# Layer 2's maps of a CIN tower: one running clamped sum on VectorE in place of ReLU on ScalarE and lane sums on GpSimd

## Chip, cores and metric

One core of a Trainium2 chip runs the kernel. The metric is device time in microseconds (us), the median of the runs shown. The page, the waits, the timelines and the windows come from one profiled execution.

## The reference

39 embedding tables (16 wide) are looked up for 2048 rows and go through a compressed interaction network (CIN) of three layers with 128 maps each. The second half of the maps of layers 0 and 1 and all maps of layer 2 are summed over the 16 embedding columns (the lanes) and feed an MLP.

```python
x0 = inputs; xk = inputs
for idx, (W, b) in enumerate(params):
    z = jnp.einsum('bhd,bkd,hks->bsd', x0, xk, W) + b[None, :, None]
    z = jax.nn.relu(z)
    if idx != n_layers - 1:
        half = z.shape[1] // 2
        xk = z[:, :half, :]
        direct.append(z[:, half:, :])
    else:
        direct.append(z)
logit = jnp.sum(jnp.concatenate(direct, axis=1), axis=-1)
...
h = jnp.concatenate([z, dense_ctx], axis=1)
h = jnp.maximum(h @ W_top1 + b_top1, 0.0)
h = jnp.maximum(h @ W_top2 + b_top2, 0.0)
y = h @ W_top3
```

## The kernel before

The batch is cut into 16 tiles t of 128 rows (`BT`), the 16 lanes into 4 steps q of 4 lanes (`Q`). A chunk c = 4t + q has 4 x 128 = 512 columns (`CHUNK`); there are 64. The engines run a loop over t = 1 to 14 (TensorE, VectorE, ScalarE; GpSimd and SP shifted by two steps), with the first and last tiles written out.

A chunk is a fixed list of 24 items (`ITEMS`), and every engine walks that list in order: items 0 to 9 are layer 1, items 10, 11 and 13 the last three of layer 2 of the chunk before, items 12 and 14 to 16 layer 0 of the next chunk, items 17 to 23 the first seven (j = 0 to 6) of layer 2. The last chunk (`LAST_ITEMS`) has layer 1, the tail of layer 2, its head and its tail, without layer 0. For an item VectorE multiplies a replicated pair of rows of x0 (`x0rep`, loaded by SP's DMAs once the product before has read it) with the maps of the layer before (`product`, L612; layer 0's rotated rows L592), 128x1024. TensorE contracts the product with the weights and adds up in one of the PSUM banks `ps_z0`, `ps_z1`, `ps_z2` for layers 0 to 2. There are three kinds of item: WHOLE goes to TensorE as f32 (L837). V and G are split: ScalarE rounds the product to `hi` (L729), VectorE (kind V) or GpSimd (kind G) subtracts to get `lo` (L342, for the stacked pair L344 and L345), and TensorE makes passes over both (L879, L853). A chunk has nine items of kind G and six of kind V.

GpSimd also issues the gathers for the tile after next (39 a tile, L481) between its `lo`s. In a step, ahead of its eighth `lo` (item 20), it runs `lane_sums` of the chunk before (L485): it waits for the ReLUs of all three layers, `s_direct0` to `s_direct2`, and adds the halves of `direct` (128 x 2 x 512: slot 0 holds the direct halves of layers 0 and 1, slot 1 layer 2) into `lanesum` (L495, or L499 and L502). For q = 3 the last add (L513) makes `logit`, which SP spills to DRAM.

ScalarE's own order within the head of layer 2 is: `relu_maps` of layer 1 (into `maps2`, which VectorE's item 17 needs), `hi` 17 and 18, the copy and storing of rows of x0, then `relu2` (L720) at item 18, `relu_direct` of layer 1 at item 19, `hi` of 20 and 21, and `relu_maps` of layer 0 (into `maps1`) at item 22. `relu2` reads `ps_z2` of the chunk before, once TensorE has done item 13; TensorE's item 17 starts a new sum in `ps_z2` and waits for `s_direct2`.

After the last chunk: ScalarE and VectorE split the weights of the MLP, whose buffers are those of the CIN, and four blocks of 512 columns run through it.

Of the kernel before, what the change touches and what calls it, by code (L numbers as in the profile page):

```python
# [62 lines left out]
DIRECT1_PLACE = 2  # L63
RELU2_PLACE = 1
MAPS1_PLACE = 5
# [77 lines left out]
def upto(c, k, kinds=ALL):  # L143

    own = count(items_of(c)[:k + 1], kinds)
    return own if isinstance(c, int) and c < 0 else before(c, kinds) + own
# [33 lines left out]
def dlrm_tower(nc, tables, ids, dense_t, ident, w0a, w0b, w1_whole, w2_whole, w_split, cin_bias, wt1, wt1d, bt1,  # L180
               wt2, bt2, wt3, x0rows, logits, out):
    with ExitStack() as ctx:
        def sb(name, shape, dt=F32):
            return ctx.enter_context(nc.sbuf_tensor(name, shape, dt))
# [4 lines left out]
        def sem(name):  # L189
            return ctx.enter_context(nc.semaphore(name))  # L190
# [22 lines left out]
        lo = sb("lo", [P, LOS, 2, CHUNK], F32R)  # L213
        direct = sb("direct", [P, 2, 2, CHUNK])
        lanesum = sb("lanesum", [P, 2, CHUNK // 2])
        logit = sb("logit", [P, 2, P])
# [23 lines left out]
        hidden = x0rep[:, 0:3, :, :].rearrange("p a b n -> p (a b) n")  # L240
        y_sb = direct[0:1, :, :, :].rearrange("p a b n -> p (a b n)")

# [38 lines left out]
        s_direct1 = sem("s_direct1")  # L281
        s_direct2 = sem("s_direct2")
        s_add = sem("s_add")
# [15 lines left out]

        ADDS = 2 * Q  # L300
        block = ctx.enter_context(nc.Block())
# [27 lines left out]
        def product_of(q, c, k):  # L329

            if items_of(c)[k][2] == V:
                return ps_v[:, :, :]
            return prod[:, slot_of(q, c, k, STORED, PRODS), :, :]
# [143 lines left out]
        def _(pool):  # L477
# [7 lines left out]
            def lane_sums(t, q):  # L485

                c, half = Q * t + q, CHUNK // 2
                r = direct[:, q % 2, :, :]
                pool.wait_ge(s_direct0, c + 1)
                pool.wait_ge(s_direct1, c + 1)  # L490
                pool.wait_ge(s_direct2, c + 1)
                done = ADDS * t + (2 * q - 1 if q else 0)
                wait_past(pool, s_add, done)
                if q == 0:
                    pool.tensor_tensor(lanesum[:, :, :], r[:, :, 0:half], r[:, :, half:], ALU.add) \  # L495
                        .then_inc(s_add, 1)
                    pool.wait_ge(s_add, done + 1)
                else:
                    pool.tensor_tensor(lanesum[:, :, :], lanesum[:, :, :], r[:, :, 0:half], ALU.add) \  # L499
                        .then_inc(s_add, 1)  # L500
                    pool.wait_ge(s_add, done + 1)
                    pool.tensor_tensor(lanesum[:, :, :], lanesum[:, :, :], r[:, :, half:], ALU.add) \  # L502
                        .then_inc(s_add, 1)
                    pool.wait_ge(s_add, done + 2)
                pool.sem_inc(s_sum, 1)
                if q == Q - 1:
                    last = isinstance(t, int) and t == BT - 1
                    if last:

                        pool.wait_ge(s_prod, upto(c, at(c, 2, HEAD2 - 1)))  # L510
                    else:
                        wait_past(pool, s_spill, 16 * t)
                    pool.tensor_tensor(all_logits[:, :, P * t:] if last else logit[:, :, :],  # L513
                                       lanesum[:, :, 0:P], lanesum[:, :, P:half], ALU.add).then_inc(s_add, 1)

# [45 lines left out]
        def _(dve):  # L561
# [34 lines left out]
            def product(c, q, k):  # L596
# [12 lines left out]
                if j == 0:  # L609
# [3 lines left out]
                    .then_inc(s_prod, 1)  # L613

            def step(t, q, late):

                c = Q * t + q
                items = items_of(c)
                for k, (layer, j, kind) in enumerate(items):

                    waits = items is LAST_ITEMS and (layer, j) == (2, 0)
                    while late and (late[0][3] <= k or waits or kind == V):
                        ago, q1, k1, _ = late.pop(0)
                        make_lo(dve, nc.vector.tensor_tensor, c - ago, q1, k1, s_lov)
                    product(c, q, k)
                    if kind == V:
                        late.append((0, q, k, k + LAG))
                return [(ago + 1, q1, k1, due - len(items)) for ago, q1, k1, due in late]
# [10 lines left out]
            for j in range(I0):  # L639
                rotate(0, j, product_of(0, -1, j))  # L640
            late = []
            for q in range(Q):
# [11 lines left out]
            def subtract(dst, x, x_hi, done):  # L654
                nc.vector.tensor_tensor(dst, x, x_hi.bitcast(F32), ALU.subtract).then_inc(done, 1)
# [5 lines left out]
            dve.wait_ge(s_mlp_hi, 1)  # L661
            subtract(w1_lo, wt1_sb, w1_hi, s_mlp_lo)
            dve.wait_ge(s_mlp_hi, 2)
            subtract(w2_lo, wt2_sb, w2_hi, s_mlp_lo)
# [16 lines left out]
        def _(act):  # L681
# [33 lines left out]
            def relu_direct(z, layer, rows, parity, done):  # L715

                nc.scalar.activation(direct[rows:rows + HALF, parity, 0, :], z[rows:rows + HALF, :], ACT.Relu,  # L717
                                     bias=cb_sb[rows:rows + HALF, layer:layer + 1]).then_inc(done, 1)

            def relu2(c, parity, contracted):  # L720
                act.wait_ge(s_used, contracted)
                nc.scalar.activation(direct[:, parity, 1, :], ps_z2[:, :], ACT.Relu,  # L722
                                     bias=cb_sb[:, 2:3]).then_inc(s_direct2, 1)

# [7 lines left out]
            def step(t, q):  # L732
# [5 lines left out]
                for k, (layer, j, kind) in enumerate(items):  # L738
# [13 lines left out]
                    if k == head + DIRECT1_PLACE:  # L752
                        relu_direct(ps_z1, 1, 0, q % 2, s_direct1)
                    if k == head + RELU2_PLACE and not first:
                        relu2(c - 1, (q + 1) % 2, upto(c, at(c, 2, I1 - 1)))
                    if k == head + MAPS1_PLACE and more:
# [4 lines left out]

            act.wait_ge(s_cin_w, 16 * CIN_LOADS)
            nc.scalar.activation(w_hi[:, :, :, :], stage, ACT.Copy).then_inc(s_whi, 1)
            spread_first()
# [19 lines left out]
            nc.scalar.activation(w1_hi, wt1_sb, ACT.Copy).then_inc(s_mlp_hi, 1)  # L784
            relu2(end, end % 2, upto(end, len(LAST_ITEMS) - 1))
            nc.scalar.activation(w2_hi, wt2_sb, ACT.Copy).then_inc(s_mlp_hi, 1)
# [4 lines left out]
            def mlp(n):  # L791
# [19 lines left out]
                act.wait_ge(s_y, n + 1)  # L811
                if isinstance(n, int) and n == 0:
                    act.wait_ge(s_sum, CHUNKS)
                nc.scalar.activation(y_sb[0:1, bass.ds(NB * n, NB)], ps_z2[0:1, :], ACT.Copy).then_inc(s_yc, 1)
# [8 lines left out]
        def _(pe):  # L823
# [35 lines left out]
            def contract(c, q, k, counted=True):  # L859
# [4 lines left out]
                if j == 0:  # L864

                    wait_past(pe, (s_direct0, s_direct1, s_direct2)[layer], c + 1 if layer == 0 else c)
                if layer == 0:
# [68 lines left out]
            def mlp(n):  # L936
# [28 lines left out]
                if isinstance(n, int) and n == 0:  # L965
                    pe.wait_ge(s_direct2, CHUNKS)
                for k in range(M2):
# [80 lines left out]
```

## Time and profile before

| | us |
|---|---|
| median of 3 runs (2474.35 to 2482.43) | 2478.19 |
| the profiled execution | 2467.07 |
| its span, first to last instruction | 2465.2 |
| TensorE matmuls busy | 2361.6 (96%) |
| VectorE busy | 2223.7 (90%) |
| GpSimd busy | 2138.6 (87%) |
| ScalarE busy | 1410.4 (57%) |

The busy shares are means over the span. The chain that ended last lies 48% on TensorE, 15% on GpSimd and 10% on VectorE. Matmuls are pipelined, so that starts of matmuls, not their lengths, tell the pace. In a row of the timeline the first number is the start in us from the span's beginning, the second the duration; a bracket holds the engine's idle time before it and what ended it. Merged rows (x2, x3) hold several instructions.

### The profile page before, as it was taken

The numbers are of one execution on the slowest core, as the hardware profiler recorded it, in microseconds if no ns is written. First come the engines' busy times: TensorE is split into PE (matmuls) and PEld (weight loads), VectorE is DVE, ScalarE is ACT, GpSimd is POOL, SyncE is SP. The second block draws the span as 40 slices with busy tenths as digits, with TensorE's granted clock in tenths as the row PEclk, the third lists the DMA queues.
The fourth block names the chain that finished last, engine by engine and source line by source line (L and its number), as shares of the span: only waits on it lengthen the run. The fifth ranks groups of instructions, "written<-read, shape, count | busy, mean of one in ns | idle before, by whom it ended". The sixth has DMA issues, their size and how long they took to land.

```text
span 2465.2 us, 35308 instructions
## 1 busy us (share of the span) xinstructions
PE 2361.6 (96%) x8280; PEld 1535.5 (62%) x8280; DVE 2223.7 (90%) x2073; ACT 1410.4 (57%) x1582; POOL 2138.6 (87%) x1332
## 2 busy tenths in 40 slices
PE   0799999999999999999999999999999999999989
PEld 0466666666666666666666666666666666666656
DVE  0599999999999999999999999999999999999982
ACT  1365565655556565555556565555656555565555
POOL 7689999999999999899999999999999999976670
PEclk9899999999999999999999999999999999999999
DMA  2766766666776666776677667667667766776640
GB/s 67 216 195 202 206 194 207 206 187 190 206 203 192 211 204 182 198 206 198 191 211 201 191 199 206 196 188 210 199 191 205 206 192 190 203 202 198 202 123 1
DMA packets 166937, 466.72 MB, mean 189 GB/s; under 512 B 53483, under 2 KB 67947, under 8 KB 159258
## 3 DMA queue, kind: packets, MB, share of 16 engines
q1 hardware_dynamic: 133850, 349.03, 51.0%
q10 hardware_dynamic: 13020, 111.62, 11.8%
q0 software_dynamic: 19968, 5.15, 2.8%
q14 instruction: 86, 0.70, 0.1%
q8 instruction: 13, 0.21, 0.0%
HBM read 455.78 MB, written 9.84 MB: 189 GB/s over the span
## 4 chain that ended last, share of the span: by engine, by line
PE 48%; POOL 15%; issue 15%; DVE 10%; ACT 3%; SPq 2%; DMA 1%; DVEq 1%; POOLq 0%; ACTq 0%
PE ps_z L837 21%; PE ps_z L879 15%; POOL lo L342 10%; PE ps_z L853 10%; POOL emb L481 5%; DVE prod L612 4%; DVE prod L592 2%; SPq L400 2%; DVE ps_v L612 2%; ACT hi L729 2%; DMA x0rep<-x0rows 1%; DVE lo L342 1%; PE ps_x L829 1%; DVE hi L345 1%; ACT maps L712 0%
## 5 line engine op out<-in xcount | busy, mean ns | idle before, releaser
L342 POOL TENSOR_TENSOR lo<-prod,hi 128x1024 fp32r<-128x1024 f32 x576 | 1382.5, 2402 | 126.8 <-ACT hi L729 75.8
L612 DVE TENSOR_TENSOR prod<-x0rep,maps 128x1024 f32<-128x1024 f32 x896 | 1064.0, 1214 | 27.8 <-DMA x0rep<-x0rows 21.5
L837 PE MATMUL ps_z<-prod,w_sb 128*128 128x512 f32 (+1 forms) x2176 | 1011.8, 594 | 10.8 <-DVE prod L592 10.8
L729 ACT ACTIVATE hi<-prod 128x1024 fp32r<-128x1024 f32 x576 | 610.3, 1060 | 462.4 <-DVE prod L612 443.9
L879 PE MATMUL ps_z<-hi,w_lo 128*128 128x512 f32 x1792 | 764.9, 427 | 7.8 <-ACT hi L729 6.4
L853 PE MATMUL ps_z<-lo,w_hi 128*128 128x512 f32 x1792 | 697.1, 470 | 23.6 <-POOL lo L342 20.0
L879 PE MATMUL ps_z<-hi,w_hi 128*128 128x512 f32 x1792 | 708.6, 395 | 0.0
L481 POOL DMA_INDIRECT emb<-tbl,ids_sb x624 | 599.1, 960 | 123.6 <-issue 103.7
L837 PEld LDWEIGHTS ps_z<-prod,w_sb 128*128 128x128 f32 (+1 forms) x2176 | 412.8, 190 | 362.6 <-issue 305.9
L612 DVE TENSOR_TENSOR ps_v<-x0rep,maps 128x1024 f32<-128x1024 f32 x384 | 470.6, 1226 | 82.5 <-issue 57.7
L729 ACT ACTIVATE hi<-ps_v 128x1024 fp32r<-128x1024 f32 x384 | 392.9, 1023 | 201.1 <-DVE ps_v L612 189.1
L853 PEld LDWEIGHTS ps_z<-lo,w_hi 128*128 128x128 f32 x1792 | 332.6, 189 | 237.9 <-issue 125.7
L879 PEld LDWEIGHTS ps_z<-hi,w_lo 128*128 128x128 f32 x1792 | 337.2, 188 | 112.0 <-issue 36.3
L879 PEld LDWEIGHTS ps_z<-hi,w_hi 128*128 128x128 f32 x1792 | 337.4, 188 | 102.4 <-issue 30.1
L342 DVE TENSOR_TENSOR lo<-ps_v,hi 128x1024 fp32r<-128x1024 f32 x256 | 311.5, 1217 | 0.2
L592 DVE TENSOR_TENSOR prod<-ps_x,x0rot 117x1024 f32<-117x1024 f32 (+1 forms) x256 | 266.2, 1080 | 16.2 <-DMA x0rot<-x0rows 16.2
L712 ACT ACTIVATE maps<-ps_z,cb_sb 64x512 f32<-64x512 f32 x256 | 166.7, 651 | 191.4 <-PE ps_z L837 184.4
L722 ACT ACTIVATE direct<-ps_z,cb_sb 128x512 f32<-128x512 f32 x64 | 43.9, 686 | 106.4 <-DVE prod L612 96.9
L344 DVE TENSOR_TENSOR lo<-ps_v,hi 128x512 fp32r<-128x512 f32 x128 | 87.8, 686 | 10.6 <-PE ps_z L837 5.8
L829 PE MATMUL ps_x<-ident_sb,emb_rot 128*117 128x128 f32 x256 | 39.3, 277 | 54.6 <-ACT emb_rot L697 54.6
L345 DVE TENSOR_TENSOR hi<-ps_v,hi 64x512 fp32r<-64x512 f32 x128 | 88.9, 695 | 1.7
L717 ACT ACTIVATE direct<-ps_z,cb_sb 64x512 f32<-64x512 f32 x128 | 86.7, 677 | 4.0 <-DVE prod L612 2.3
(64 smaller groups left out, 648.5 us busy)
## 6 DMA issues: line engine op xcount, KB each, us to landing
x0rep<-x0rows SPq DMA_DIRECT2D x640, 256.0 KB, 4.4
x0rep<-x0rows SPq DMA_DIRECT2D x1280, 128.0 KB, 4.5
x0rot<-x0rows ACTq DMA_DIRECT2D x62, 1638.0 KB
emb<-tbl,ids_sb POOLq DMA_INDIRECT x624
x0rows<-x0stack ACTq DMA_DIRECT2D x62, 78.0 KB
x0rows<-x0stack ACTq DMA_DIRECT2D x62, 42.0 KB
x0rep<-w_split SPq DMA_DIRECT2D x1, 1920.0 KB, 7.8
logits<-logit SPq DMA_DIRECT2D x15, 128.0 KB, 4.0
```

Of the source, the lines that this page charges most:

```text
L342: op(low, product, high.bitcast(F32), ALU.subtract).then_inc(done, 1)
L344: op(low[:, 0, :], product[:, 0, :], high[:, 0, :].bitcast(F32), ALU.subtract)
L345: op(high[HALF:, 1, :], product[HALF:, 1, :], high[HALF:, 1, :].bitcast(F32), ALU.subtract) \
L481: pool.indirect_dma_start(emb[:, f, :], None, tables[f][:, :], bass.IndirectOffsetOnAxis(ap=ids_sb[:, f:f + 1], axis=0)).then_inc(s_gather ...
L592: nc.vector.tensor_tensor(out[0:ROWS0, 0:tiles, :], ps_x[0:ROWS0, None, :].broadcast_to([ROWS0, tiles, CHUNK]), x0rot[0:ROWS0, 2 * j:2 * j ...
L612: nc.vector.tensor_tensor(out, pair(parity, j), twice(maps), ALU.mult) \
L712: nc.scalar.activation(maps[half:half + HALF, :], z[rows:rows + HALF, :], ACT.Relu, bias=cb_sb[rows:rows + HALF, layer:layer + 1]).then_in ...
L717: nc.scalar.activation(direct[rows:rows + HALF, parity, 0, :], z[rows:rows + HALF, :], ACT.Relu, bias=cb_sb[rows:rows + HALF, layer:layer ...
L729: nc.scalar.activation(hi[:, split_slot(q, c, k, HIS), :, :], product_of(q, c, k), ACT.Copy).then_inc(s_hi, 1)
L837: last = nc.tensor.matmul(z[:, :], w[0:rows, tile, :], x[0:rows, i, :], start=first and i == 0, stop=final and i == len(tiles) - 1)
L853: last = nc.tensor.matmul(z[:, :], w, x, start=False, stop=j == I1 - 1 and i == len(passes) - 1)
L879: nc.tensor.matmul(z[:, :], w[:, row, i, :], hi[:, hi_slot, i, :], start=j == 0 and i == 0 and w is w_lo, stop=False)
```

## The change

Layer 2's ReLU and bias use relu(z + b) = max(z, -b) + b. VectorE reads `ps_z2` of each chunk with one instruction (`keep`): the larger of z and `floor2` = -b, added to `kept`, which for q = 0 starts from `lift2` = 4b. ScalarE makes `floor2` and `lift2` once at the start. `relu2` goes, and `direct` and `lanesum` lose their second slot. GpSimd folds `kept` only after the fourth chunk of a tile: its last sum has three adds where there was one. In VectorE's order keep stands ahead of item 22; for the last chunk it stands between the two splits of the MLP's weights. `y_sb` moves from `direct` to `prod`.

```diff
-        direct = sb("direct", [P, 2, 2, CHUNK])
-        lanesum = sb("lanesum", [P, 2, CHUNK // 2])
+        direct = sb("direct", [P, 2, CHUNK])
+        lanesum = sb("lanesum", [P, CHUNK // 2])
+        kept = sb("kept", [P, CHUNK])
+        kept_half = sb("kept_half", [P, CHUNK // 2])
+        floor2 = sb("floor2", [P, 1])
+        lift2 = sb("lift2", [P, 1])
...
-        y_sb = direct[0:1, :, :, :].rearrange("p a b n -> p (a b n)")
+        y_sb = prod[0:1, 0:2, :, :].rearrange("p a b n -> p (a b n)")
...
-        ADDS = 2 * Q
+        ADDS = 2 * Q + 2
...
             def lane_sums(t, q):
-                r = direct[:, q % 2, :, :]
+                r = direct[:, q % 2, :]
                 pool.wait_ge(s_direct0, c + 1)
                 pool.wait_ge(s_direct1, c + 1)
-                pool.wait_ge(s_direct2, c + 1)
...
-                    pool.tensor_tensor(lanesum[:, :, :], lanesum[:, :, :], r[:, :, 0:half], ALU.add) \
-                        .then_inc(s_add, 1)
+                    pool.tensor_tensor(lanesum[:, :], lanesum[:, :], r[:, 0:half], ALU.add).then_inc(s_add, 1)
                     pool.wait_ge(s_add, done + 1)
...
-                    pool.tensor_tensor(all_logits[:, :, P * t:] if last else logit[:, :, :],
-                                       lanesum[:, :, 0:P], lanesum[:, :, P:half], ALU.add).then_inc(s_add, 1)
+                    into = all_logits[:, :, P * t:] if last else logit[:, :, :]
+                    pool.tensor_tensor(into[:, 0, :], lanesum[:, 0:P], lanesum[:, P:half], ALU.add).then_inc(s_add, 1)
+                    pool.wait_ge(s_keep, c + 1)
+                    pool.tensor_tensor(kept_half[:, :], kept[:, 0:half], kept[:, half:], ALU.add).then_inc(s_add, 1)
+                    pool.wait_ge(s_add, done + 4)
+                    pool.tensor_tensor(into[:, 1, :], kept_half[:, 0:P], kept_half[:, P:half], ALU.add) \
+                        .then_inc(s_add, 1)
...
+            def keep(t, q, contracted):
+
+                dve.wait_ge(s_used, contracted)
+                if q == 0:
+                    wait_past(dve, s_add, ADDS * t)
+                    total = lift2[:, 0:1].broadcast_to([P, CHUNK])
+                else:
+                    dve.wait_ge(s_keep, Q * t + q)
+                    total = kept[:, :]
+                nc.vector.scalar_tensor_tensor(kept[:, :], ps_z2[:, :], floor2[:, 0:1], total, ALU.max,
+                                               ALU.add).then_inc(s_keep, 1)
...
                 for k, (layer, j, kind) in enumerate(items):
+                    if k == at(c, 2, 0) + KEEP_PLACE and items is not FIRST_ITEMS:
+                        keep(*((t, q - 1) if q else (t - 1, Q - 1)), upto(c, at(c, 2, I1 - 1)))
...
+            dve.wait_ge(s_floor, 2)
...
             subtract(w1_lo, wt1_sb, w1_hi, s_mlp_lo)
+            keep(BT - 1, Q - 1, upto(end, len(LAST_ITEMS) - 1))
...
-                    if k == head + RELU2_PLACE and not first:
-                        relu2(c - 1, (q + 1) % 2, upto(c, at(c, 2, I1 - 1)))
...
+            nc.scalar.activation(floor2[:, :], cb_sb[:, 2:3], ACT.Copy, scale=-1.0).then_inc(s_floor, 1)
+            nc.scalar.activation(lift2[:, :], cb_sb[:, 2:3], ACT.Copy, scale=float(Q)).then_inc(s_floor, 1)
...
-            relu2(end, end % 2, upto(end, len(LAST_ITEMS) - 1))
+            act.wait_ge(s_used, upto(end, len(LAST_ITEMS) - 1))
...
-                    wait_past(pe, (s_direct0, s_direct1, s_direct2)[layer], c + 1 if layer == 0 else c)
+                    wait_past(pe, (s_direct0, s_direct1, s_keep)[layer], c + 1 if layer == 0 else c)
```

`KEEP_PLACE` is 5.

## Rows read from the trace of the kernel before

**Rows 1.** Windows, steady: us; busy (count) PE, PEld, DVE, ACT, POOL; clock, DMA share, GB/s.

```profile
500.00:1000.00 500.00, 496.29 (x1749) 323.17 (x1748) 472.67 (x442) 294.03 (x328) 463.47 (x291) 1.00 0.69 199
```

**Rows 2.** Timeline of TensorE: first matmul of item 17 in five chunks, one stall.

```profile
442.17 0.80 PE L879 MATMUL ps_z<-hi,w_lo 128*128 128x512 f32 x1
...
477.73 0.80 PE L879 MATMUL ps_z<-hi,w_lo 128*128 128x512 f32 x1
...
513.63 0.80 PE L879 MATMUL ps_z<-hi,w_lo 128*128 128x512 f32 x1
...
549.70 0.80 PE L879 MATMUL ps_z<-hi,w_lo 128*128 128x512 f32 x1
...
573.35 1.19 PE L853 MATMUL ps_z<-lo,w_hi 128*128 128x512 f32 x4 [0.68 <-POOL lo L342]
...
586.33 0.80 PE L879 MATMUL ps_z<-hi,w_lo 128*128 128x512 f32 x1
```

**Rows 3.** The same point where no gathers are left, four chunks apart.

```profile
2173.00 0.80 PE L879 MATMUL ps_z<-hi,w_lo 128*128 128x512 f32 x1
...
2315.18 0.80 PE L879 MATMUL ps_z<-hi,w_lo 128*128 128x512 f32 x1
```

**Rows 4.** Timeline of GpSimd in the same trip and its waits.

```profile
544.82 2.41 POOL L342 TENSOR_TENSOR lo<-prod,hi 128x1024 fp32r<-128x1024 f32 x1
...
548.35 1.29 POOL L499 TENSOR_TENSOR lanesum<-lanesum,direct 128x512 f32<-128x512 f32 x1
...
551.25 0.74 POOL L513 TENSOR_TENSOR logit<-lanesum 128x256 f32<-128x256 f32 x1 [0.25 <-POOL lanesum L502]
551.95 2.39 POOL L342 TENSOR_TENSOR lo<-prod,hi 128x1024 fp32r<-128x1024 f32 x1
...
599.50 2.39 POOL L342 TENSOR_TENSOR lo<-prod,hi 128x1024 fp32r<-128x1024 f32 x1 [0.98 <-PE ps_z L853]
602.46 2.42 POOL L342 TENSOR_TENSOR lo<-prod,hi 128x1024 fp32r<-128x1024 f32 x1 [0.57 <-ACT hi L729]
```

**Rows 5.** Timeline of VectorE: item 17 of five chunks, the loop's end, items 22 and 23.

```profile
433.55 1.23 DVE L612 TENSOR_TENSOR ps_v<-x0rep,maps 128x1024 f32<-128x1024 f32 x1 [1.86 <-issue]
...
469.09 1.23 DVE L612 TENSOR_TENSOR ps_v<-x0rep,maps 128x1024 f32<-128x1024 f32 x1 [0.96 <-issue]
...
505.03 1.23 DVE L612 TENSOR_TENSOR ps_v<-x0rep,maps 128x1024 f32<-128x1024 f32 x1 [1.35 <-issue]
...
515.25 0.69 DVE L344 TENSOR_TENSOR lo<-ps_v,hi 128x512 fp32r<-128x512 f32 x1 [1.09 <-issue]
...
541.07 1.23 DVE L612 TENSOR_TENSOR ps_v<-x0rep,maps 128x1024 f32<-128x1024 f32 x1 [0.33 <-issue]
...
547.86 2.35 DVE L612 TENSOR_TENSOR prod<-x0rep,maps 128x1024 f32<-128x1024 f32 x2
...
577.71 1.23 DVE L612 TENSOR_TENSOR ps_v<-x0rep,maps 128x1024 f32<-128x1024 f32 x1 [1.95 <-issue]
```

**Rows 6.** Timeline of ScalarE: rounding of item 18 and layer 2's ReLU.

```profile
543.45 1.06 ACT L729 ACTIVATE hi<-prod 128x1024 fp32r<-128x1024 f32 x1
...
546.94 0.69 ACT L722 ACTIVATE direct<-ps_z,cb_sb 128x512 f32<-128x512 f32 x1 [1.74 <-DVE prod L612]
```

**Rows 7.** Waits of VectorE from 137 to 2320 us: total us, times, longest.

```profile
DVE prod L612 <- DMA x0rep<-x0rows: 16.8, 27, 1.3
```

**Rows 8.** Timeline of VectorE: products of 1024, 1024 and 512 elements, next start.

```profile
1008.46 2.94 DVE L592 TENSOR_TENSOR prod<-ps_x,x0rot 117x1024 f32<-117x1024 f32 x3
1011.32 1.22 DVE L612 TENSOR_TENSOR ps_v<-x0rep,maps 128x1024 f32<-128x1024 f32 x1
```

**Rows 9.** Timeline of all engines in the last chunk, head of layer 2.

```profile
2377.26 1.23 DVE L612 TENSOR_TENSOR ps_v<-x0rep,maps 128x1024 f32<-128x1024 f32 x1 [1.92 <-ACT maps L712]
...
2381.33 0.50 PE L879 MATMUL ps_z<-hi,w_lo 128*128 128x512 f32 x1 [1.39 <-ACT direct L722]
...
2394.32 1.92 ACT L780 ACTIVATE hi<-x0rot 80x2048 fp32r<-80x2048 f32 x1 [2.01 <-PE ps_z L853]
```

More of the change, by code:

```diff
@@ L63 @@
 DIRECT1_PLACE = 2
-RELU2_PLACE = 1
+KEEP_PLACE = 5
 MAPS1_PLACE = 5
@@ L281, in dlrm_tower @@
         s_direct1 = sem("s_direct1")
-        s_direct2 = sem("s_direct2")
+        s_floor = sem("s_floor")
+        s_keep = sem("s_keep")
         s_add = sem("s_add")
@@ L494, in lane_sums @@
                 if q == 0:
-                    pool.tensor_tensor(lanesum[:, :, :], r[:, :, 0:half], r[:, :, half:], ALU.add) \
-                        .then_inc(s_add, 1)
+                    pool.tensor_tensor(lanesum[:, :], r[:, 0:half], r[:, half:], ALU.add).then_inc(s_add, 1)
                     pool.wait_ge(s_add, done + 1)
                 else:
-                    pool.tensor_tensor(lanesum[:, :, :], lanesum[:, :, :], r[:, :, 0:half], ALU.add) \
-                        .then_inc(s_add, 1)
+                    pool.tensor_tensor(lanesum[:, :], lanesum[:, :], r[:, 0:half], ALU.add).then_inc(s_add, 1)
                     pool.wait_ge(s_add, done + 1)
-                    pool.tensor_tensor(lanesum[:, :, :], lanesum[:, :, :], r[:, :, half:], ALU.add) \
-                        .then_inc(s_add, 1)
+                    pool.tensor_tensor(lanesum[:, :], lanesum[:, :], r[:, half:], ALU.add).then_inc(s_add, 1)
                     pool.wait_ge(s_add, done + 2)
@@ L715, in relu_direct @@
             def relu_direct(z, layer, rows, parity, done):
-                nc.scalar.activation(direct[rows:rows + HALF, parity, 0, :], z[rows:rows + HALF, :], ACT.Relu,
+                nc.scalar.activation(direct[rows:rows + HALF, parity, :], z[rows:rows + HALF, :], ACT.Relu,
                                      bias=cb_sb[rows:rows + HALF, layer:layer + 1]).then_inc(done, 1)
[L720 to L723, printed above, removed]
             def round_hi(c, q, k):
@@ L811, in mlp @@
                 act.wait_ge(s_y, n + 1)
-                if isinstance(n, int) and n == 0:
-                    act.wait_ge(s_sum, CHUNKS)
                 nc.scalar.activation(y_sb[0:1, bass.ds(NB * n, NB)], ps_z2[0:1, :], ACT.Copy).then_inc(s_yc, 1)
@@ L965, in mlp @@
                 if isinstance(n, int) and n == 0:
-                    pe.wait_ge(s_direct2, CHUNKS)
+                    pe.wait_ge(s_keep, CHUNKS)
                 for k in range(M2):
```

## The prediction

> **What bounds the kernel now.** I read the busy shares of a steady stretch first, then the timeline of each engine over one trip of the loop (one batch tile, four chunks), and last the end of the program.
>
> In a steady 500 us all three of TensorE, VectorE and GpSimd are nearly full: 496.3, 472.7 and 463.5 us busy, with the full TensorE clock granted (1.00) [rows 1]. Shares can't say which one sets the pace, so I use a fixed point in each chunk: the first matmul of item 17 (layer 2, j = 0). In one trip it starts at 442.17, 477.73, 513.63, 549.70 and 586.33 [rows 2]: chunks of 35.56, 35.90, 36.07 and 36.63 us, together 144.16. Near the end, where GpSimd issues no more gathers, four chunks take 2315.18 - 2173.00 = 142.18, or 35.55 each [rows 3]. That is TensorE's own work. So a steady trip carries 144.16 - 142.18 = 1.98 us of stalls, and the largest is named: at 573.35 TensorE waits 0.68 for a `lo` from GpSimd [rows 2].
>
> GpSimd is in fact the pace-maker: in the whole trip up to 602.46 its only waits of some size are 0.98 and 0.57, at 599.50 and 602.46 [rows 4]. About 142.6 of 144.16 us is its own work. VectorE waits 0.96, 1.35, 0.33 and 1.95 us ahead of item 17 [rows 5], which needs layer 1's maps; its own trip is 144.16 - 4.59 = 139.57 us, counting the 1.09 at its loop's end [rows 5]. ScalarE has room.
>
> Fourteen such trips lie between TensorE's item 17 at 153 us and at 2173 us. All of TensorE's stalls there are worth about 14 x 1.98 = 28 us: the most that relieving GpSimd can give.
>
> **The change, part by part.**
>
> ScalarE loses `relu2`, 0.69 us a chunk, begun at 546.94 after 1.74 of waiting [rows 6]. The `relu` of layer 0's maps behind it waits for TensorE anyway, and GpSimd takes the next `lo` only after its sums. Worth nothing. Two 128x1 activations at the start lie beside the gathers that VectorE waits for: nothing.
>
> GpSimd's two adds of 128x512 a chunk become 128x256. The rows give 1.29 us for the first size (548.35) and 0.74 for the second (551.25) [rows 4]. So the q = 1 to 3 sums are 1.10 us shorter and the q = 0 one 0.55. But the trip's last sum, now 3.60 us (548.35 to the next `lo` at 551.95, of which the last add and its wait are about 1), becomes five adds: 0.82 + 0.99 + 0.50 + 0.99 + 0.46 = 3.76, with 0.25 for a wait on its own result and 0.46 for an add of 128x128, an estimate on the slope of 0.55 per 256 elements. It gets 0.2 longer. Its new wait on VectorE's `s_keep` costs nothing in the steady trip: the sum begins 7.3 us after VectorE's item 17, and keep is done about 7.4 after it (next paragraph), with three adds ahead of that wait. Behind it are queued GpSimd's `lo` of item 20, TensorE's work on it, and the spill on SP, which is not urgent.
>
> Where does the relief go? GpSimd can't start the `lo` of item 18 before ScalarE's `hi` of it is done, 543.45 + 1.06 = 544.51 against 544.82 now [rows 4, 6]: only 0.3 us earlier. So each chunk's relief counts only from its own sum to the next layer 1. The sums in steps 2 and 3 get 1.10 shorter ahead of stalls of 0.35 and 0.52 (35.90 and 36.07 less 35.55): both go. In step 1 there is no stall to remove. The sum in step 0 gets no shorter, so its chunk, 577.71 - 541.07 = 36.64 between VectorE's item 17s [rows 5], becomes 36.64 - 0.3 + 0.2 = about 36.5.
>
> VectorE gains one `keep` a chunk, 512 elements with one operand in PSUM. No row shows this instruction. The nearest: three tensor-tensors, of 1024, 1024 and 512 elements, take 2.86 us to the next start (1008.46 to 1011.32) [rows 8]; with 1.13 for each long one, 0.60 is left. Lower end 0.60. Upper end: the 0.69 of the 512-element one at 515.25 [rows 5], plus 0.22 for a wait on a result before it can go on, is 0.91. I take 0.60, as keep's waits are old by then. It sits ahead of item 22, which starts 547.86 - 541.07 = 6.79 after item 17 [rows 5]; keep ends at about 7.4. TensorE's next item 17 needs it (the bank is free only then) and starts 549.70 - 541.07 = 8.63 after VectorE's [rows 2, 5]: 1.2 us of room. Queued behind keep are products 22 and 23 and the next layer 1.
>
> The Trainium skill, page "VectorE: DVE Perf Modes", section "The DRAIN you can't avoid", says that the next VectorE instruction does not start until the pipeline has emptied. By that keep would cost its full 0.69, and the result below would be about 14 x 3 x 0.09 = 4 us later. The trace shows long instructions of 1.22 us starting 1.13 apart, so for unheld ones the measurement goes against it.
>
> So three chunks from step 1's item 17 to step 0's: TensorE needs 3 x 35.55 = 106.6. VectorE needs 541.07 - 433.55 - (0.96 + 1.35 + 0.33) = 104.88 [rows 5], plus 3 x 0.60 = 106.7. The two are level. With the fourth chunk's 36.5 the trip is 143.2 against 144.16: 0.96 saved, 14 times, -13.4 us.
>
> Given back: VectorE's waits for the copies of x0, 16.8 us over 27 waits [rows 7], were hidden by its idle time ahead of item 17. Now there is none, except 1.2 in one chunk of four. Nothing to all of it can show: 0 to 17. A VectorE that comes later to items 0 to 4 also gives those DMAs 0.6 us more, so I take a third, +6.
>
> The end: in the last chunk layer 2's head comes right after its tail, with no layer 0 between. TensorE starts it at 2381.33, after 1.39 for ScalarE's `direct` [rows 9]. After the change it needs keep, which VectorE issues 6.8 us after its own item at 2377.26 [rows 9]: done at 2384.7. That is +3.4. ScalarE's rounding of the dense input, waiting for TensorE until 2394.32 [rows 9], passes it on; a later wait of TensorE for GpSimd may take up part. I take +2.5.
>
> **Sum:** -13.4 + 6 + 2.5 = -4.9 us. The profiled execution took 2467.07 (span 2465.2), so 2462 in its own terms. The median of the runs shown is 2478.19, 11 us above that execution; against it the forecast is 2473.3.
>
> **The rivals.**
>
> A, VectorE becomes the bound and the kernel is slower. It is level already. For each 0.1 us that keep costs over 0.60, a trip gets 0.3 longer (4.2 us in all); from 0.72 the 4.9 are gone. At 0.91 the 13.4 us are gone (14 x 0.93 = 13). With all DMA waits in the open, +17, and the end's +3, it is 2498; with half of the waits 2490. For it: no slack left in rows 5. Against it: nothing shows that keep is held.
>
> B, all of GpSimd's stalls go, the last one too, if the `hi` it waits on comes earlier than I think. TensorE's 142.2 a trip is then the bound, and VectorE's 139.57 + 2.4 = 142.0 just fits: -28 + 3 = 2453. Against it: the longer sum sits exactly ahead of the largest stall.
>
> C, the stalls move but nothing is won: each DMA wait of VectorE goes through and keep costs 0.65: -13.4 + 2.1 + 12 + 2.5 = +3, or 2481.
>
> **How the numbers follow.** Forecast (2466 to 2477) 0.45; C (2477 to 2486) 0.25; A (over 2486) 0.2; B (under 2462) 0.1. The range that keeps eight in ten is 2458 to 2491: from the forecast with no DMA wait in the open (-13.4 + 2.5, 2467) on towards B, and up to A with half of the waits. A difference under 0.3% (7.4 us) can't be told from none here. The forecast's own case lies partly beyond -7.4: faster 0.35, same 0.42, slower 0.23.
>
> **What would show it.** keep at 0.60 to 0.69 us, next start 0.6 later. TensorE's item 17s 35.55 apart in three chunks of four and about 36.5 in the fourth, with its stall for `lo` still there. VectorE's waits ahead of item 17 gone in three of four. GpSimd idle for its `hi` in every chunk. In the last chunk TensorE waiting for VectorE until about 2384 less what was saved. It would be wrong if keep took over 0.75, if TensorE waited for it in steady chunks, or if VectorE waited for GpSimd's sums.

## The result, and the profile of the changed kernel

| | before | after |
|---|---|---|
| median of the first comparison (5 runs each) | 2475.35 us | 2455.46 us |
| ratio | | 0.9929 [0.991, 0.9948] |
| profiled execution (span) | 2467.07 (2465.2) | 2457.64 (2455.8) |
| median of all runs in this study | 2473.9 (63 runs) | 2455.7 (14 runs) |

The change is worth 18 to 20 us between these medians (16 in the repeated comparison below). The forecast was 2473.3, that is 4.9 us less than before, with a range from 2458: the right sign, less than a third of the size, and 2.5 us outside the range.

Windows of the changed kernel, steady stretch, columns as in [rows 1]:

```profile
500.00:1000.00 500.00, 497.32 (x1760) 326.22 (x1759) 487.97 (x462) 290.19 (x317) 456.54 (x301) 1.00 0.69 201
```

VectorE went from 472.7 to 488.0 us busy of 500, GpSimd from 463.5 to 456.5, ScalarE from 294.0 to 290.2.

Timeline of TensorE, the changed kernel: item 17 of five chunks (answers [rows 2]), the stall that is left, and the same point where no gathers are left (answers [rows 3]):

```profile
589.12 0.80 PE L894 MATMUL ps_z<-hi,w_lo 128*128 128x512 f32 x1
...
624.68 0.80 PE L894 MATMUL ps_z<-hi,w_lo 128*128 128x512 f32 x1
...
660.21 0.80 PE L894 MATMUL ps_z<-hi,w_lo 128*128 128x512 f32 x1
...
695.76 0.80 PE L894 MATMUL ps_z<-hi,w_lo 128*128 128x512 f32 x1
...
719.27 0.97 PE L868 MATMUL ps_z<-lo,w_hi 128*128 128x512 f32 x3 [0.69 <-POOL lo L347]
...
732.26 0.80 PE L894 MATMUL ps_z<-hi,w_lo 128*128 128x512 f32 x1
```

The chunks are 35.56, 35.53, 35.55 and 36.50 us, together 143.14. Three run at TensorE's own 35.55, and the fourth keeps its stall for `lo`: as the forecast had it (35.55 three times and about 36.5). Without gathers four chunks take 142.18, as before.

Timeline of VectorE, the changed kernel (answers [rows 5]): item 17, `keep`, and the loop's end.

```profile
616.04 1.23 DVE L618 TENSOR_TENSOR ps_v<-x0rep,maps 128x1024 f32<-128x1024 f32 x1 [0.35 <-issue]
...
622.83 0.75 DVE L630 SCALAR_TENSOR_TENSOR kept<-ps_z,floor,kept 128x512 f32<-128x512 f32 x1
623.49 2.35 DVE L618 TENSOR_TENSOR prod<-x0rep,maps 128x1024 f32<-128x1024 f32 x2
...
651.59 1.23 DVE L618 TENSOR_TENSOR ps_v<-x0rep,maps 128x1024 f32<-128x1024 f32 x1 [0.36 <-issue]
...
661.91 0.69 DVE L349 TENSOR_TENSOR lo<-ps_v,hi 128x512 fp32r<-128x512 f32 x1 [0.51 <-issue]
```

`keep` lasts 0.75 us, waits for nothing, and the next product starts 0.66 after its start. It comes 6.8 us after item 17, as forecast. In three chunks of four the waits ahead of item 17 are down to about 0.35 or gone. One of about 1 is left in the fourth:

```profile
580.50 1.23 DVE L618 TENSOR_TENSOR ps_v<-x0rep,maps 128x1024 f32<-128x1024 f32 x1 [1.11 <-issue]
```

The wait at the loop's end went from 1.09 to 0.51.

Timeline of GpSimd, the changed kernel (answers [rows 4]): the trip's long sum.

```profile
694.42 0.73 POOL L502 TENSOR_TENSOR lanesum<-lanesum,direct 128x256 f32<-128x256 f32 x1
695.24 0.73 POOL L504 TENSOR_TENSOR lanesum<-lanesum,direct 128x256 f32<-128x256 f32 x1
696.21 0.46 POOL L515 TENSOR_TENSOR logit<-lanesum 128x128 f32<-128x128 f32 x1 [0.25 <-POOL lanesum L504]
696.63 0.74 POOL L517 TENSOR_TENSOR kept_half<-kept 128x256 f32<-128x256 f32 x1
697.45 0.46 POOL L519 TENSOR_TENSOR logit<-kept_half 128x128 f32<-128x128 f32 x1
697.87 2.38 POOL L347 TENSOR_TENSOR lo<-prod,hi 128x1024 fp32r<-128x1024 f32 x1
```

Five adds take 697.87 - 694.42 = 3.45 us, where the four of before took 3.60; the forecast had 3.76. The add that needs `keep` waits for nothing.

The last chunk and what follows it, timeline of TensorE, the changed kernel (answers [rows 9]):

```profile
2375.83 0.80 PE L894 MATMUL ps_z<-hi,w_lo 128*128 128x512 f32 x1 [4.91 <-DVE kept L630]
...
2394.60 1.96 PE L961 MATMUL ps_v<-x0rep 128*128 128x512 f32 x4 [2.67 <-DVE hi L676]
```

TensorE's wait at layer 2's head grew from 1.39 to 4.91: +3.5, for +3.4 in the forecast. A wait for GpSimd that stood a little later in the kernel before has no counterpart now:

```profile
2388.75 0.73 PE L853 MATMUL ps_z<-lo,w_hi 128*128 128x512 f32 x2 [1.25 <-POOL lo L342]
```

I split each profiled execution at TensorE's item 17 of the third chunk (153.27 us before, 154.90 after) and of the last but one (2350.28, 2341.26): start, loop, end. The loop is 14 trips with gathers, one without (142.18) and a chunk of 35.11. In this pair the loop went from 2197.0 to 2186.4, -10.6, the start by +1.6, and the end from 114.9 to 114.5. The sum is -9.4, while the medians are 18 to 20 apart. Two questions remain: which term was mis-sized, and what of this is one execution's luck.

### The profile page after: what moved, and what is told of

Same layout as the page of the kernel before. It is cut to its first block, busy times and chain, and to the rows that moved or that the text cites. A ratio compares the mean times of both kernels' runs of the same rounds, so it can differ in the third digit from the quotient of the medians.

```text
span 2455.8 us, 35439 instructions
## 1 busy us (share of the span) xinstructions
PE 2352.2 (96%) x8280; PEld 1537.5 (63%) x8280; DVE 2258.8 (92%) x2137; ACT 1377.8 (56%) x1520; POOL 2089.4 (85%) x1364
## 4 chain that ended last, share of the span: by engine, by line
PE 79%; POOL 10%; issue 6%; DVE 1%; ACT 1%; DMA 1%; SPq 1%; POOLq 0%; DVEq 0%; ACTq 0%
PE ps_z L852 32%; PE ps_z L894 27%; PE ps_z L868 16%; POOL lo L347 5%; POOL emb L486 4%; PE ps_x L844 1%; SPq L405 1%; DMA x0rep<-x0rows 1%; ACT hi L746 1%; PE ps_z L984 0%; DVE ps_v L618 0%; ACT direct L739 0%; PE ps_z L949 0%; PE ps_z L948 0%; PE ps_z L947 0%
## 5 line engine op out<-in xcount | busy, mean ns | idle before, releaser
L618 DVE TENSOR_TENSOR prod<-x0rep,maps 128x1024 f32<-128x1024 f32 x896 | 1063.6, 1215 | 16.4 <-DMA x0rep<-x0rows 11.7
L852 PE MATMUL ps_z<-prod,w_sb 128*128 128x512 f32 (+1 forms) x2176 | 1011.5, 594 | 12.4 <-DVE prod L598 12.4
L844 PEld LDWEIGHTS ps_x<-ident_sb,emb_rot 128*117 128x117 f32 x256 | 37.2, 182 | 61.8 <-issue 55.6
```

The lines of the kernel that those rows point to most:

```text
L618: nc.vector.tensor_tensor(out, pair(parity, j), twice(maps), ALU.mult) \
L844: last = nc.tensor.transpose(ps_x[0:ROWS0, P * d:P * (d + 1)], emb_rot[:, LANES * q + d, :], ident_sb[:, :])
L852: last = nc.tensor.matmul(z[:, :], w[0:rows, tile, :], x[0:rows, i, :], start=first and i == 0, stop=final and i == len(tiles) - 1)
```

## The experiments

All labels beginning with `b_` start from the kernel before, the others from the changed kernel, except `pool_alone`. "Before" ran beside each set: medians 2474.27 (17 runs), 2472.13 (17 runs) and 2474.26 (7 runs).

**The two kernels again.** `b_again` and `a_again` change nothing.

> The kernel before, unchanged, for a second trace of it. Question: the one profiled execution of before took 2467.07 us while its other runs took 2474 to 2482. Theory 1 (that execution was a quick one by chance, the steady trip of 144.16 us is the same in all): this trace has trips of about 144.2 between starts of item 17 and differs only in places, with a total between 2466 and 2482. Theory 2 (other executions have longer trips, because GpSimd, with 1.5 us to spare in a trip, passes each late event on): a total near 2476 comes with trips of 144.5 to 145 or with several trips well over 144.2.

> The changed kernel, unchanged, for a second trace and more times. Both theories: 2454 to 2460 us. If before's executions spread over 16 us and this one's over 6, the change also takes away spread; a second trace should again have steady trips of 143.0 to 143.5 us.

`b_again` 2473.9, ratio 1.0004 [0.9993, 1.0015]; `a_again` 2458.06, 0.9937 [0.9917, 0.9957]. The gain repeats. The profiled pair is only 2.2 us apart in span, though: 2465.1 and 2462.9.

**GpSimd's relief without VectorE's part.** The kernel before, layer 2's maps left out of the lane sums (layer 2's sums are missing from the output, `relu2` still runs):

```diff
-        lanesum = sb("lanesum", [P, 2, CHUNK // 2])
+        lanesum = sb("lanesum", [P, CHUNK // 2])
...
-                r = direct[:, q % 2, :, :]
+                r = direct[:, q % 2, 0, :]
...
-                    pool.tensor_tensor(lanesum[:, :, :], r[:, :, 0:half], r[:, :, half:], ALU.add) \
+                    pool.tensor_tensor(lanesum[:, :], r[:, 0:half], r[:, half:], ALU.add) \
```

> From the kernel before: GpSimd no longer adds layer 2's slot (128x256 in place of 128x512), ScalarE still does relu2, VectorE gets nothing new. Left out: layer 2's sums (its half of the logits repeats the other half). Theory (GpSimd's relief is the whole gain of a steady trip, VectorE's keep costs nothing there): chunks of 35.55 in three of four, the fourth about 35.6 to 35.8 because here the last sum gets shorter too (by 0.8), so a trip of 142.3 to 142.6 and 2448 to 2456 us, a little better than the changed kernel. Rival (ScalarE's relief or keep's place matters): trips stay above 143.5, 2465 us or more.

2441.98, ratio 0.9879 [0.986, 0.9897], 32 us under before and 6 under the low end of its expectation; eight of its fourteen trips take 142.2 to 142.5. So GpSimd set the pace and most of TensorE's stalls hung on it. The changed kernel gets 18 of these 32. By the profiles, set against the means of the changed kernel further down, the rest lies mostly in the loop (2175.9 against 2187.2), where the changed kernel keeps the stall of its fourth chunk, and in the end (111.8 against 114.8), where it waits for `keep`.

**GpSimd's sums at full size again.** The changed kernel, with each lane sum over 128x512 as before:

```diff
-        lanesum = sb("lanesum", [P, CHUNK // 2])
+        lanesum = sb("lanesum", [P, 2, CHUNK // 2])
...
-                r = direct[:, q % 2, :]
+                r = direct[:, q % 2, None, :].broadcast_to([P, 2, CHUNK])
```

> From the changed kernel: GpSimd's lane sums run over 128x512 again (each half twice over), 1.29 us each in place of 0.74; all else as changed. Theory (the gain is GpSimd's relief): the stalls of 0.35 and 0.5 in two chunks of a trip come back, and the chunk with the five-add sum gets 1.1 us longer than in the changed kernel, so trips of 145.0 to 145.5 and 2483 to 2492 us, slower than before. Rival (ScalarE without relu2, or the shorter wait for the bank, is worth something): at most 2475 us. Also: the timed runs of before lie some 8 us over its two profiled executions, those of the changed kernel do not; if that belongs to a GpSimd that is full, it shows here as well, by 8 us or more.

2493.12, ratio 1.0077 [1.0057, 1.0097]: 37 us above the changed kernel, and 1 above its expectation. Waits of TensorE between 137 and 2320 us, first this kernel:

```profile
PE ps_z L868 <- POOL lo L347: 38.6, 62, 1.4
```

and of the changed kernel:

```profile
PE ps_z L868 <- POOL lo L347: 12.4, 20, 0.8
```

Four chunks take 145.6 here against 143.1. Of the 3.9 us that GpSimd gets back per trip (seven adds, 0.55 each), 2.5 reach the end: 14 x 2.5 = 35. The reason for the gain is the halved sum.

**`keep` issued twice.**

```diff
+                nc.vector.scalar_tensor_tensor(spare[:, :], ps_z2[:, :], floor2[:, 0:1], total, ALU.max,
+                                               ALU.add)
                 nc.vector.scalar_tensor_tensor(kept[:, :], ps_z2[:, :], floor2[:, 0:1], total, ALU.max,
```

> From the changed kernel: VectorE runs keep twice, the first time into a spare buffer (0.66 us more a chunk). Theory (VectorE with one keep has 1 to 2 us left in a trip and sets the time as soon as that is used up): three chunks of 35.85 to 36.2 and a trip of 144.3 to 144.8, 2472 to 2480 us. Rival (VectorE has room because TensorE's floor and the copies' waits hide it): under 2463 us.

2466.1 (12 runs), ratio 0.9975 [0.996, 0.9991]: between the two expectations, 10 us above the changed kernel. Timeline of VectorE, this kernel:

```profile
546.74 0.74 DVE L631 SCALAR_TENSOR_TENSOR spare<-ps_z,floor,kept 128x512 f32<-128x512 f32 x1
547.40 0.74 DVE L633 SCALAR_TENSOR_TENSOR kept<-ps_z,floor,kept 128x512 f32<-128x512 f32 x1
548.06 2.34 DVE L619 TENSOR_TENSOR prod<-x0rep,maps 128x1024 f32<-128x1024 f32 x2
```

Each costs 0.66. Four more a trip are 2.64 us, yet the trip grew by only 0.48, from 143.14 to 143.62. So VectorE still had some 2.2 us of a trip to spare in the changed kernel, which the waits above make up: 1.11 ahead of one item 17, 0.35 and 0.36 ahead of two, 0.51 at the loop's end. The profiled execution was the quickest of the twelve (2461.86); 14 x 0.48 is 6.7 of the 10 us between medians, and the rest isn't placed. The forecast's "level" (106.6 against 106.7) put it nearer to the bound than it is.

**ScalarE's relief taken back.** The changed kernel with an unused activation where `relu2` stood:

```diff
+                    if k == head + 1 and not first:
+                        act.wait_ge(s_used, upto(c, at(c, 2, I1 - 1)))
+                        nc.scalar.activation(spare[:, :], cb_sb[:, 2:3].broadcast_to([P, CHUNK]), ACT.Relu)
```

> The changed kernel, with ScalarE given back a 128x512 activation in each chunk at the place where the ReLU of layer 2 stood, behind the same wait; its result is used by nothing. The forecast priced ScalarE's relief at nothing. Theory: same time as the changed kernel, 2453 to 2460, trips of 143.1 to 143.3, ScalarE's busy time up by 64 x about 0.5 to 0.7 = 32 to 45 us. Rival (part of the gain was ScalarE's): the ReLU of layer 0's maps or the next rounding comes later, GpSimd waits longer for hi, and the trips get 0.3 to 0.7 longer: 2462 to 2468.

2456.44, ratio 0.9928 [0.9911, 0.9945], trips of 143.18. ScalarE's relief is worth nothing that can be seen, as forecast (63 activations of 628 ns stand in its profile; they read SBUF, while one from PSUM took 0.69, and nothing waits for them).

**The place of the gathers.** Is there more to take from the stall that is left, and does that need the change? GpSimd begins its gathers of step 1 after the third `lo`:

```diff
-                start, summed = GATHER_PLACE if q == 2 else 0, SUM_PLACE
+                start, summed = {2: GATHER_PLACE, 1: 2}.get(q, 0), SUM_PLACE
```

> From the changed kernel: in step q = 1 GpSimd begins its ten gathers at its third lo in place of its first, so that two gathers (2.2 us) leave the stretch ahead of the stall that is left in each trip (0.8 to 0.9 us, TensorE on GpSimd's lo in the fourth chunk). Theory (TensorE's 35.55 a chunk is the floor and that stall is GpSimd's alone): trips of 142.2 to 142.5, so 0.7 to 0.9 less in 14 trips, about 2443 to 2447 us. Rival A (VectorE, whose own trip with keep is about 142.2, is the bound by now): trips stay at 142.8 or more, with VectorE never idle ahead of item 17, 2451 us or more.

> The kernel before, with one constant changed: in step 1 GpSimd starts its gathers after the third lo and not at the first (in the changed kernel the same edit brought a trip to 142.18 and the median to 2442). The question is whether that gain needs the change. Theory one: the change's relief and the place of the gathers act on the same stalls, and in the kernel before GpSimd's own work of about 142.6 us a trip, with sums of 3.6 us in each chunk, leaves no room: each trip stays at 143.0 or above, median 2458 to 2472. Rival: the place of the gathers was the whole matter, and the sums' size hardly counts: trips of 142.2 to 142.6 and a median of 2440 to 2450, so that GpSimd's larger sums cost under 8 us.

On the changed kernel: 2442.23, ratio 0.9872 [0.9853, 0.9892], 1 us under its theory, with regular trips of 142.18. On the kernel before: 2451.95, ratio 0.9913 [0.9897, 0.993]. In the second, trips are 143.0, which is the first theory's number, but the median lies below what it gave and above the rival's. Timeline of TensorE of `b_gathers_late`, the chunk that carries the largest stall in both kernels:

```profile
545.15 0.80 PE L879 MATMUL ps_z<-hi,w_lo 128*128 128x512 f32 x1
...
580.70 0.80 PE L879 MATMUL ps_z<-hi,w_lo 128*128 128x512 f32 x1
```

35.55: the stall of 0.68 is gone, while the chunks of 35.90 and 36.02 are still there. The edit removes just the stall that the change leaves, and the change just those that the edit leaves: 144.15 a trip as it was, 143.14 with the change, 143.03 with the edit, 142.18 with both. The one constant gives as much as the change does, and in the regular trips the two add up but for 0.2 us (1.97 of 1.01 + 1.12). In the medians they don't quite: the edit alone gives 22 us, the change 18, and both 32. Where the other 8 are lost isn't shown.

**The end.** In the last chunk `keep` is issued at item 3 after the head instead of item 5:

```diff
-                    if k == at(c, 2, 0) + KEEP_PLACE and items is not FIRST_ITEMS:
+                    if k == at(c, 2, 0) + (3 if items is LAST_ITEMS else KEEP_PLACE) and items is not FIRST_ITEMS:
```

> From the changed kernel: in the last chunk keep stands two items earlier (before item 20's counterpart), so that TensorE need not wait 4.9 us for it. Theory (that wait is on the path to the MLP): TensorE's head of layer 2 starts about 3.3 us sooner and the MLP 2 to 3.3 us sooner, 2452 to 2456 us. Rival (what comes after takes it up: ScalarE's rounding and VectorE's splits, or the clock falls in the pause before the MLP): no difference that can be measured.

> Both the later gathers (2442 us by themselves) and the earlier keep in the last chunk. Theory: 2438 to 2441 us, the sum of both. Rival (tail takes nothing): 2441 to 2444 us.

`tail_keep` 2452.59, ratio 0.9918 [0.9897, 0.9939]; `tail_gathers`, which adds the gathers' edit, 2437.72 (4 runs), 0.9859 [0.9834, 0.9884]. The latter is the best version here, 18 us under the changed kernel. Timeline of TensorE of `tail_keep`, the last chunk:

```profile
2367.52 0.50 PE L894 MATMUL ps_z<-hi,w_lo 128*128 128x512 f32 x1 [1.51 <-DVE kept L630]
```

The wait is 1.51 where it was 4.91, and the end lasts 111.75 us against a mean of 114.8, 3.1 less. The wait for `keep` is paid nearly in full, though TensorE's clock has a part in both ends (last section).

**Five profiles of each kernel.** What a single pair can't tell, more profiles of the unchanged kernels can.

> The kernel before unchanged, one more profile. Both profiled executions of it so far took 2467, at the low end of its timed runs of 2467 to 2483 with a median near 2474. If executions differ by chunks held up by late copies of x0, one of 2472 or more shows, between 153 and 2350 us, several chunks above 37 us more than the 2197.0 and 2199.6 us that this stretch took in the two others, with the end unchanged at 112 to 115. If the time differs elsewhere, the stretch stays at 2197 to 2200.

> The changed kernel unchanged, one more profile. Its two profiled executions took 2457.6 and 2464.8; the loop from 154 to 2350 us took 2186.4 and 2193.5, the end 114.5 and 115.5. Theory: a loop of 2183 to 2194, an end of 114.5 to 115.5 with the wait of 4.91 us for keep in it, trips without a late copy at 143.0 to 143.3.

> The kernel before unchanged, a fourth profile. The three so far took 2467.1, 2466.9 and 2471.5; their loops (the third item 17 to the last in the loop) 2197.0, 2199.6 and 2201.6, their ends 114.9, 112.1 and 113.6. Theory (executions differ in the loop, by single chunks of 37 us and more): one at the timed median of 2474 or above has a loop of 2203 or more with at least five chunks above 36.7. Rival: the surplus lies ahead of the loop or in the end.

> The kernel before unchanged, a fifth profile; expected as for the fourth: if above 2472, then a loop of 2202 or more, with steady trips still at 144.1 to 144.3 where no chunk is held up.

> The changed kernel unchanged, a fourth profile. The three so far took 2457.6, 2464.8 and 2461.1 (mean 2461.2), with loops of 2186.4, 2193.5 and 2188.1. If the distance between the two kernels is really about 18 us in the loop, executions near its timed median of 2456 have a loop of 2186 or less, and none of the profiled ones of before one below 2197.

> The changed kernel unchanged, a fifth profile; expected as for the fourth: 2453 to 2462, an end of 114.5 to 115.5 and undisturbed trips of 143.0 to 143.3.

| profiled execution | time | start | loop | end | held up |
|---|---|---|---|---|---|
| before | 2467.07 | 153.3 | 2197.0 | 114.9 | 1.6 |
| `b_again` | 2466.91 | 153.4 | 2199.6 | 112.1 | 4.2 |
| `b_look` | 2471.54 | 154.5 | 2201.6 | 113.6 | 6.2 |
| `b_look2` | 2473.59 | 154.9 | 2204.8 | 112.1 | 9.4 |
| `b_look3` | 2471.45 | 153.5 | 2202.5 | 113.7 | 7.1 |
| mean | 2470.1 | 153.9 | 2201.1 | 113.3 | 5.7 |
| after | 2457.64 | 154.9 | 2186.4 | 114.5 | 5.3 |
| `a_again` | 2464.75 | 154.0 | 2193.5 | 115.5 | 12.4 |
| `a_look` | 2461.13 | 156.2 | 2188.1 | 115.0 | 7.0 |
| `a_look2` | 2452.05 | 153.2 | 2182.4 | 114.6 | 1.3 |
| `a_look3` | 2455.95 | 154.0 | 2185.4 | 114.6 | 4.3 |
| mean | 2458.3 | 154.5 | 2187.2 | 114.8 | 6.1 |

"Held up" is the loop less what it takes by its regular trips: 14 x 144.15 + 142.18 + 35.11 = 2195.4 before, and with 143.13 instead 2181.1 after (144.15 and 143.13 are the medians of four neighbouring chunks in most of these executions).

`b_look2` has the surplus that was looked for. Timeline of TensorE there, in a chunk of 1748.37 - 1709.77 = 38.60 us:

```profile
1716.44 0.73 PE L853 MATMUL ps_z<-lo,w_hi 128*128 128x512 f32 x2 [0.49 <-POOL lo L342]
...
1728.28 0.73 PE L853 MATMUL ps_z<-lo,w_hi 128*128 128x512 f32 x2 [1.38 <-POOL lo L342]
1735.37 1.20 PE L853 MATMUL ps_z<-lo,w_hi 128*128 128x512 f32 x4 [0.68 <-POOL lo L342]
```

and of VectorE, same kernel, where it waits for a copy of x0 a little earlier:

```profile
1722.39 1.22 DVE L612 TENSOR_TENSOR prod<-x0rep,maps 128x1024 f32<-128x1024 f32 x1 [0.31 <-DMA x0rep<-x0rows]
```

Its expectation asked for a loop of 2203 or more with five such chunks at a time of about 2474; it has 2204.8 at 2473.6, and five above 36.8. So executions differ mostly in the loop. The two of the changed kernel that lie at or below its median have loops of 2182.4 and 2185.4, and none of before is under 2197, as expected. Between means the kernels are 11.8 us apart: loop -13.9, start +0.6, end +1.6.

The held-up chunks cost both kernels about the same, 5.7 and 6.1 us. In `b_look2` four of those five come right after, or with, waits of VectorE for copies that add up to 2 us or more in a chunk; across all profiles some smaller ones have no such wait near them. VectorE's waits for the copies, over the same stretch as [rows 7], are shorter after the change. `b_look3`:

```profile
DVE prod L612 <- DMA x0rep<-x0rows: 19.6, 29, 1.4
```

`a_look3`:

```profile
DVE prod L618 <- DMA x0rep<-x0rows: 9.3, 14, 1.1
```

The five of before are 16.8, 15.3, 15.9, 18.5 and 19.6 us, mean 17.2; the five of after 8.6, 15.6, 12.0, 6.4 and 9.3, mean 10.4. With the second `keep` they are nearly gone. `keep_twice`:

```profile
DVE prod L619 <- DMA x0rep<-x0rows: 1.0, 2, 0.7
```

In `pool_alone`, where the trips are shorter and VectorE does no `keep`, they are 22.4. VectorE's work isn't all that moves them, though: in `b_gathers_late`, where it is as before, they are 9.1. These three are one profile each.

## Why the prediction missed

**What held.** GpSimd as the pace-maker (`pool_alone` and `pool_full`, from both sides). The two stalls of 0.35 and 0.52 gone and the third kept; its trip of 143.2, measured 143.1. `relu2` at nothing. `keep`'s place in VectorE's order, its wait in the last chunk, and no wait for it in GpSimd's sum. The regular trips' saving, -13.4 in the sum, is -14.3 (2181.1 - 2195.4).

**The step that failed: the +6 for the waits given back.** The forecast took a third of VectorE's 16.8 us of waits for copies of x0 as coming into the open once its idle time ahead of item 17 was gone. Over five profiles each, chunks held up cost 5.7 us before and 6.1 after: +0.4, not +6. Two parts of the step were off. It took the waits as hidden before the change, while in the mean of five profiles chunks were already held up by 5.7 us beside waits of 17.2; the forecast's own profile showed only 1.6 beside 16.8. And it gave too little to an effect that it named itself: the waits fell, from 17.2 to 10.4 us. The cover did get thinner, as the forecast had it: held-up time was 0.33 of the waits before and 0.59 after. An estimate from these figures: at that 0.59, waits of 17.2 would have held chunks up by 10.1 us, 4.4 more than before, close to the +6; so the fall of the waits is what took the term away. It rests on the held-up chunks being due to these waits, which holds for most of the large ones and isn't shown for all. That a later VectorE finds more of the copies landed fits the 1.0 us of `keep_twice`, but `b_gathers_late` shows that something else moves them too. VectorE also had about 2.2 us a trip in hand (`keep_twice`), so cover was left. `a_again`, with 15.6 us of waits and trips of 143.6, shows that they can come through in one execution.

**`keep` and VectorE's slack.** `keep` costs 0.66 to the next start, where 0.60 was taken and 0.60 to 0.91 bounded. By the forecast's own rule, 0.3 us a trip for each 0.1 over, that should have cost 14 x 0.18 = 2.5 us, and it cost nothing that shows: the balance of VectorE against TensorE over three chunks was too tight, since it didn't count that the loop-end wait would shrink. Rival A, VectorE as the bound, was therefore farther off than its chance of 0.2 says: even a second `keep` brings it to only 2466. The Trainium skill (page "VectorE: DVE Perf Modes", section "The DRAIN you can't avoid") says that the next instruction does not start until the pipeline is empty, and then that one which is not held starts earlier. The forecast named the first half alone, and went by its rows instead; by that half the next start would be at 0.75. The trace has 0.66, and 0.66 again between the two of `keep_twice`. By the same page of the Trainium skill, section "Two Vector instructions with no wait between them", a held instruction starts only when every earlier one on VectorE has finished; these rows, where the next one starts 0.09 us before that, are of the other kind.

**The rivals.** The measured time falls into rival B's band (under 2462, chance 0.1, its number 2453), but not for B's reason: the last stall stayed (a fourth chunk of 36.50), and the changed kernel reached TensorE's 142.2 a trip only with the gathers moved. Rival C had the waits come through, and they didn't.

**The end.** +2.5 in the sum, +1.6 between means. The wait itself is +3.5, as forecast at +3.4, and the later wait of TensorE for GpSimd (1.25 us) is gone, the take-up that the forecast allowed for. Two things that it had not counted come in: behind the longer wait TensorE's clock falls, which costs 1.2 to 2.1 us (last section), and TensorE's wait ahead of the MLP shrinks from 3.61 to 2.67. Where the clock was 1.00 at the start of the dense part, the end takes 112.1 before and 114.5 to 115.5 after, +2.4 or more. That this is so near +2.5 is in part luck, as the two nearly cancel. In three of the five executions of before the clock was lower there, and this brings the means nearer.

With -14.3 for -13.4, +0.4 for +6, +1.6 for +2.5, and +0.6 for a start that was taken as nothing, the sum is -11.7, against -11.8 between the mean times.

**The step to the median.** The sum was made on an execution of 2467.07, and 11 us were added to reach 2478.19. Both ends were unusual: over 63 runs the kernel's median is 2473.9, and only two of them are under 2467.07. That execution has 1.6 us of held-up chunks where 5.7 is the mean. Set against 2473.9, the same -4.9 would have given 2469.0; so this step put the forecast 4.3 us too high, and the +6 is the largest part of the rest that I can account for.

**What stays open.** The means of all runs are 2473.6 and 2457.5, 16 us apart, and the medians 18; the five profiled executions of each kernel give 11.8. Single executions scatter by about 4 us, and the others have no trace here, so that I can't say where these 4 to 6 us lie or whether they are scatter alone.

## What to carry to other kernels

Where three engines are nearly full, find the pace-maker per chunk, and ask of each stall which piece of its queue stands ahead of it: here a shorter piece and a moved one each removed different stalls, and a moved constant was worth as much as work handed to another engine. Waits for transfers seen in a profile needn't fall due in full when the waiting engine gets busier: here they shrank from 17.2 to 10.4 us. And set a sum against more than one profiled execution: a regular trip repeats to 0.2 us in nine of ten profiles, but the held-up chunks between trips came to anything from 1.3 to 12.4 us, as much as the effect that was forecast.

## What the runs showed of the hardware

The end of the program varies with TensorE's granted clock, in the same kernel. Windows around the start of the dense part, kernel before, first profile (columns as in [rows 1]):

```profile
2396.00:2401.00 5.00, 1.50 (x7) 0.87 (x5) 4.15 (x3) 3.22 (x5) 2.42 (x2) 0.91 0.00 0
2401.00:2406.00 5.00, 4.89 (x7) 2.26 (x8) 3.62 (x2) 0.62 (x2) 2.35 (x2) 0.50 0.00 0
```

The same place in `b_again`, 3 us later:

```profile
2398.00:2403.00 5.00, 2.23 (x10) 1.48 (x8) 3.44 (x2) 3.97 (x5) 2.18 (x2) 1.00 0.00 0
2403.00:2408.00 5.00, 4.15 (x11) 2.17 (x12) 4.90 (x4) 1.27 (x2) 3.08 (x2) 1.00 0.00 0
```

A granted clock of 0.50 is 1.2 of 2.4 GHz. The first four matmuls of the dense part (L946), in the first profile and then in `b_again`:

```profile
2401.11 3.75 PE L946 MATMUL ps_v<-x0rep 128*128 128x512 f32 x4 [3.61 <-DVE hi L655]
2403.85 1.95 PE L946 MATMUL ps_v<-x0rep 128*128 128x512 f32 x4 [3.62 <-DVE hi L655]
```

The two ends are 114.9 and 112.1. Over the five executions of before these four took 3.75, 1.95, 3.53, 1.96 and 3.60 us, with ends of 114.9, 112.1, 113.6, 112.1 and 113.7: TensorE had waited equally long ahead of all five. In the five of after, with a wait of 2.67, they took 1.95 or 1.96 each time.

In the changed kernel the clock falls at another place: right behind the wait of 4.91 us for `keep`, at the head of layer 2, in all five profiles. The stretch behind that wait in the changed kernel, and then the same place in the kernel before:

```profile
2376.00:2379.00 3.00, 3.00 (x8) 2.33 (x9) 2.99 (x4) 1.11 (x2) 2.22 (x1) 0.50 0.00 0
2381.00:2385.00 4.00, 3.67 (x13) 2.55 (x14) 4.00 (x4) 2.73 (x4) 3.92 (x3) 1.00 0.00 0
```

From the first matmul of that head to the wait ahead of the dense part, less the wait for GpSimd, TensorE takes 14.92 us before (first profile and `b_again` alike) and 16.10, 17.03, 16.50, 16.13 and 16.20 in the five of after. In `tail_keep`, where the wait is 1.51, it takes 14.91; there the clock falls at the dense part instead, as in three of before. So in the first pair (ends of 114.9 and 114.5) the clock fell in the end of both kernels, and the fall in the kernel before nearly hid what the change's longer wait cost. Why it falls at the dense part in some executions and not in others isn't shown.

The other surprise is how steady the pattern is. TensorE's chunks are 35.53 to 35.56 us wherever nothing holds them, in every kernel here, and GpSimd's adds go by size in a straight line: 1.29, 0.74 and 0.46 us for 512, 256 and 128 elements.
